# A four-layer graph network: weight products with nodes on the output partitions, 512 columns per matmul in place of 256

### Which function is being tuned?

```python
# layer 0, twice:  _rgcn, then _gate
xr = jnp.einsum('ni,rio->rno', x, W_rel)              # 3 relations, 768 x 768 each
out = x @ W_root + bias
out = out + s_r / jnp.maximum(c_r, 1.0)[:, None]      # for each relation: segment sums of xr[etype, src]
h = relu(out)
hg = jnp.einsum('bnf,gf->bng', h3, Wg[:, :F])
qg = jnp.einsum('blf,gf->blg', q, Wg[:, F:]) + bg
attn = sigmoid(hg[:, :, None, :] + qg[:, None, :, :])
qi = jnp.einsum('bnlf,blf->bnf', attn, q)
alpha = sigmoid(h3 @ Wq[:, :F].T + qi @ Wq[:, F:].T + bq)
h = alpha * tanh(qi) + (1.0 - alpha) * h3
# layers 1 and 2, each two GAT layers:
h = x @ W; al_s = (h * a_src).sum(-1); al_d = (h * a_dst).sum(-1)     # per head
alpha = segment_softmax(leaky_relu(al_s[src] + al_d[dst]))
out = segment_sum(h[src] * alpha)
# layer 3:
out = segment_sum((x @ W)[row] * norm[:, None], col) + b
```

### What was edited?

`wide` takes blocks of three row tiles with 512 columns each, two blocks for one product: a block's matmuls have 512 columns, a node tile fills a bank, and the two blocks of a pair add into the same banks. What was evicted as (two node tiles x 256 columns) is now (one node tile x 512 columns); the first node tile of a pair is announced by `nat_mm` inside the second block. A last third of 256 columns stays with `natural`. Root's weight product for an output tile is put ahead of its aggregates, and the wait for the last relation tile moves behind the first of these. In the third layer the attention terms of a tile come from two `tensor_tensor_reduce` in place of two products and a reduction. The weights are laid out on the host accordingly (`halves`); the number of blocks and of matmul columns is as before.

```diff
+        def piece(e, rest, bank):
+
+
+            c0 = e // 2 * 512
+            if e == rest:
+                return slice(0, NT), slice(c0, c0 + 256), src_natural(bank)
+            return slice(e % 2, e % 2 + 1), slice(c0, c0 + 512), ps[:, bank, :].unsqueeze(1)
+
+        def g2a_bank(e):
+
+            return (4, 5, 2, 3)[e % 4]
+
+        def piece_wait(eng, i0, n0, e, rest):
+
+            if e % 2 == 0 and e != rest:
+                eng.wait_ge(S("nat_mm"), n0 + e // 2 + 1)
+            else:
+                eng.wait_ge(S("w_used"), i0 + e + 1)
...
-                for j in range(3):
-                    sp.wait_ge(S("hg_lo"), 3 * g + j + 1)
-                    hg_rows(0, 0, slice(j * 256, (j + 1) * 256), S(f"lhs_c{j}"))
+                for j, (n, cols) in enumerate(((1, slice(0, 512)), (3, slice(512, 768)))):
+                    sp.wait_ge(S("hg_lo"), 3 * g + n)
+                    hg_rows(0, 0, cols, S(f"lhs_c{j}"))
...
-                pairs = [(t, kt) for t in range(NT) for kt in range(KT)]
+                for t in range(NT):
+                    for kt in range(KT):
+                        m = mm3(pe, ps[:, bank, t * 256:(t + 1) * 256],
+                                tuple(h[:, kt, t * P:(t + 1) * P] for h in a), tuple(q[:, kt, :] for q in wb),
+                                kt == 0, kt == KT - 1)
+                m.then_inc(S("w_used"), 1)
+
+            def wide(i, part, bank, a, fresh=None, tiles=NT):
+
+
+                w_wait(i)
+                wb = wblock(i, KT // 2, 512)
+                terms = [(t, kt) for t in range(tiles) for kt in range(3 * part, 3 * part + 3)]
                 if fresh:
-                    pairs.sort(key=lambda p: (p[1] // 2, p))
-                for n, (t, kt) in enumerate(pairs):
-                    if fresh and n % 4 == 0:
-                        pe.wait_ge(S(fresh[0]), fresh[1] + n // 4 + 1)
-
-                    m = mm3(pe, ps[:, bank, t * 256:(t + 1) * 256],
-                            tuple(h[:, kt, t * P:(t + 1) * P] for h in a), tuple(q[:, kt, :] for q in wb),
-                            n == 0 or (kt == 0 and not fresh), kt == KT - 1, skip_group_check=bool(fresh))
+                    terms.sort(key=lambda p: (p[1] // 2, p))
+                seen = part
+                for t, kt in terms:
+                    if fresh and kt // 2 >= seen:
+                        seen = kt // 2 + 1
+                        pe.wait_ge(S(fresh[0]), fresh[1] + seen)
+                    m = mm3(pe, ps[:, bank + t, :], tuple(h[:, kt, t * P:(t + 1) * P] for h in a),
+                            tuple(q[:, kt % 3, :] for q in wb), kt == 0, kt == KT - 1)
+                    if kt == KT - 1 and t < tiles - 1:
+                        m.then_inc(S("nat_mm"), 1)
                 m.then_inc(S("w_used"), 1)
...
             for j in range(3):
-                i = QG + j
-                w_wait(i)
-                if j >= 2:
-                    pe.wait_ge(S("qg_lo"), j - 1)
-                wb = wblock(i, KT, 256)
-                for rt in range(QT):
-                    for kt in range(KT):
-                        m = mm3(pe, ps[:, 2 * (j % 2) + rt // 2, (rt % 2) * 256:(rt % 2) * 256 + 256],
-                                (qTH[:, kt, rt * P:(rt + 1) * P], qTL[:, kt, rt * P:(rt + 1) * P]),
-                                tuple(q[:, kt, :] for q in wb), kt == 0, kt == KT - 1)
-                m.then_inc(S("w_used"), 1)
+                if j < 2:
+                    wide(QG + j, j, 0, (qTH, qTL), tiles=QT)
+                else:
+                    w_wait(QG + 2)
+                    pe.wait_ge(S("qg_lo"), 2)
+                    wb = wblock(QG + 2, KT, 256)
+                    for rt in range(QT):
+                        for kt in range(KT):
+                            m = mm3(pe, ps[:, rt // 2, (rt % 2) * 256:(rt % 2) * 256 + 256],
+                                    (qTH[:, kt, rt * P:(rt + 1) * P], qTL[:, kt, rt * P:(rt + 1) * P]),
+                                    tuple(q[:, kt, :] for q in wb), kt == 0, kt == KT - 1)
+                    m.then_inc(S("w_used"), 1)
...
                     if g == 0 and j in (0, 2):
-                        pe.wait_ge(S("qg_lo"), 2 + j // 2)
-                    if j >= 4:
-                        pe.wait_ge(S("rel_lo"), 9 * g + j - 3)
-                    natural(REL[g] + j, rel_bank(g, j), ht, ("hn_lo", 0) if g and j == 0 else None)
-                pe.wait_ge(S("rel_lo"), 9 * (g + 1))
+                        pe.wait_ge(S("qg_lo"), (4, 5)[j // 2])
+                    if j >= 4 and j % 2 == 0:
+                        pe.wait_ge(S("rel_lo"), 9 * g + j - (2 if j < 8 else 3))
+                    if j < 8:
+                        wide(REL[g] + j, j % 2, (j // 2 + 1 - g) % 2 * 2, ht, ("hn_lo", 0) if g and j < 2 else None)
+                    else:
+                        natural(REL[g] + j, 2 - 2 * g, ht)
+                pe.wait_ge(S("rel_lo"), 9 * (g + 1) - 1)
                 for j in range(3):
                     i = ROOT[g] + j
                     w_wait(i)
@@ -520,19 +555,22 @@
                         if ot >= 4:
                             pe.wait_ge(S("root_sum"), KT * g + ot - 3)
                         dst = banks(root_bank(ot), 2)
+                        for kt in range(KT):
+                            mm3(pe, dst[:, R * N:(R + 1) * N], tuple(q[:, kt, o * P:(o + 1) * P] for q in wb),
+                                tuple(h[:, kt, :] for h in ht), kt == 0, kt == KT - 1)
+                        if ot == 0:
+                            pe.wait_ge(S("rel_lo"), 9 * (g + 1))
                         for r in range(R):
                             for st in range(NT):
                                 c0 = r * D + ot * P
                                 for k, xr in enumerate((xrH, xrL)):
-                                    pe.matmul(dst[:, r * N:(r + 1) * N], xr[:, st, c0:c0 + P], cr[:, st, r, :],
-                                              start=st == 0 and k == 0, stop=st == NT - 1 and k == 1)
-                        for kt in range(KT):
-                            m = mm3(pe, dst[:, R * N:(R + 1) * N], tuple(q[:, kt, o * P:(o + 1) * P] for q in wb),
-                                    tuple(h[:, kt, :] for h in ht), kt == 0, kt == KT - 1)
+                                    m = pe.matmul(dst[:, r * N:(r + 1) * N], xr[:, st, c0:c0 + P], cr[:, st, r, :],
+                                                  start=st == 0 and k == 0, stop=st == NT - 1 and k == 1)
                         m.then_inc(S("root_mm" if o == 0 else "w_used"), 1)
-                pe.wait_ge(S("h2_ready"), 3 * g + 2)
-                for j in range(3):
-                    natural(HG[g] + j, 4 + j, (h2H, h2L), None if j else ("h2_ready", 3 * g))
+                pe.wait_ge(S("root_sum"), KT * g + 3)
+                for j in range(2):
+                    wide(HG[g] + j, j, 4, (h2H, h2L), ("h2_ready", 3 * g))
+                natural(HG[g] + 2, 6, (h2H, h2L))
...
             transposes(1)
-            for j in range(3):
-                natural(G1A + j, j, hT[1], None if j else ("lnL", 3))
+            for j in range(2):
+                wide(G1A + j, j, 3, hT[1], ("lnL", 3))
+            natural(G1A + 2, 2, hT[1])
             attention_N("r0 r1 r2 r3 t0 t1 o0 t2 o1 t3 o2 t4 o3 t5 o4 t6 o5 g0 t7 o6 o7")
             units_1()
             attention_1(1)
 
             transposes(2)
             for j in range(8):
-                if j >= 4:
-                    pe.wait_ge(S("gh_free"), j - 3)
-                natural(G2A + j, j % 4, hT[1], None if j else ("lnL", 6))
+                if j >= 4 and j % 2 == 0:
+                    pe.wait_ge(S("gh_free"), j - 2)
+                wide(G2A + j, j % 2, g2a_bank(j // 2 * 2), hT[1], ("lnL", 6) if j < 2 else None)
             pe.wait_ge(S("zsel_ready"), 1)
             attention_T(2, H2, 2, 2, P, 4, (0, 0, 0, 0),
                         "d2 f0 d3 f0 s0 f0 s1 o0 z0 s2 o1 s3 o2 z1 o3")
@@ -832,8 +872,9 @@
             attention_1(3)
 
             transposes(3)
-            for j in range(3):
-                natural(GCN + j, j, hT[1], None if j else ("lnL", 9))
+            for j in range(2):
+                wide(GCN + j, j, 3, hT[1], ("lnL", 9))
+            natural(GCN + 2, 0, hT[1])
...
-                    act.wait_ge(S("w_used"), REL[g] + j + 1)
-                    act.copy(xrH[:, :, j * 256:(j + 1) * 256],
-                             src_natural(rel_bank(g, j))).then_inc(S("rel_hi"), 1)
-                    split_hi(REL[g] + j + 3)
+                    if j % 2 == 0 and j < 8:
+                        act.wait_ge(S("w_used"), REL[g] + j + 1)
+                        split_hi(REL[g] + j + 3)
+                    piece_wait(act, REL[g], NAT_REL[g], j, 8)
+                    t, cs, src = piece(j, 8, (j + 2 - 2 * g) % 4)
+                    act.copy(xrH[:, t, cs], src).then_inc(S("rel_hi"), 1)
+                    if j % 2 or j == 8:
+                        split_hi(REL[g] + j + 3)
```

(179 more changed lines are left out.)

12 lines of the change are left out of this document (6 added, 6 removed).

### Where does the old version spend its time?

How to read it: one execution, slowest core, us unless ns; L and a number is a source line. 1 busy time by engine, 2 the same in 40 slices (tenths; PEclk the granted TensorE clock), 3 DMA queues, 4 the chain that set the end, 5 groups by cost and what they waited for, 6 DMA issues and landing times.

```text
span 795.0 us, 13675 instructions
## 1 busy us (share of the span) xinstructions
PE 721.6 (91%) x5029; PEld 633.9 (80%) x5035; DVE 535.9 (67%) x847; ACT 444.1 (56%) x577; POOL 475.2 (60%) x268
## 2 busy tenths in 40 slices
PE   7999999889999999998899999896959999897987
PEld 3579999857777789998677777796859699697966
DVE  7971256589999943128399999735686767786463
ACT  3942542488998945432699899643434244373321
POOL 0003783679999967873699999875502258248700
PEclk9999999999999999999999999997979999999898
DMA  8031453432133024552412211336300525103201
GB/s 333 1 120 62 142 194 120 108 84 49 41 79 120 1 81 159 199 186 83 129 41 63 57 40 40 139 140 239 100 20 35 191 101 195 45 2 125 75 20 40
DMA packets 19636, 79.45 MB, mean 100 GB/s; under 512 B 3584, under 2 KB 4480, under 8 KB 19328
## 3 DMA queue, kind: packets, MB, share of 16 engines
q1 hardware_dynamic: 18304, 72.70, 28.2%
q10 hardware_dynamic: 1280, 6.03, 1.9%
HBM read 65.35 MB, written 0.79 MB: 83 GB/s over the span
## 4 chain that ended last, share of the span: by engine, by line
PE 59%; DVE 24%; issue 6%; POOL 5%; ACT 4%; DMA 1%; SPq 0%; DVEq 0%; ACTq 0%; POOLq 0%
PE ps L291 11%; PE ps L293 11%; PE ps L292 11%; PE ps L548 8%; PE ps L564 6%; DVE prod L1434 5%; POOL fold L1200 3%; PE ps L450 2%; ACT ps L962 2%; DVE ru L1742 2%; DVE h2H L1288 1%; PE ps L573 1%; DVE upd L1377 1%; PE ps L451 1%; PE ps L787 1%
## 5 line engine op out<-in xcount | busy, mean ns | idle before, releaser
L1184 POOL TENSOR_TENSOR wL<-wraw,wH 128x1536 fp32r<-128x1536 f32 x67 | 235.9, 3524 | 227.3 <-ACT wH L860 227.0
L1200 POOL TENSOR_TENSOR fold<-prod 128x512 f32<-128x512 f32 x176 | 219.5, 1279 | 21.3 <-PE ps L564 14.0
L1434 DVE TENSOR_TENSOR prod<-ps,qT 128x1024 f32<-128x1024 f32 x192 | 223.6, 1218 | 12.8 <-PE ps L564 8.1
L962 ACT ACTIVATE ps<-ps,bcol 128x1024 f32<-128x1024 f32 x192 | 204.8, 1089 | 20.9 <-PE ps L548 20.4
L548 PE MATMUL ps<-sel,lhs 128*128 128x512 f32 x384 | 139.6, 447 | 17.3 <-DVE prod L1434 12.8
L860 ACT CAST wH<-wraw 128x1536 fp32r<-128x1536 f32 x70 | 103.4, 1479 | 48.1 <-PE ps L293 47.5
L291 PE MATMUL ps<-wH,hTH 128*128 128x256 f32 x384 | 110.0, 286 | 3.6 <-DVE hTL L1284 2.8
L564 PE MATMUL ps<-eye,fold 128*128 128x128 f32 x704 | 108.2, 277 | 2.5 <-POOL fold L1200 2.2
L293 PE MATMUL ps<-wH,hTL 128*128 128x256 f32 x384 | 109.5, 285 | 0.0
L292 PE MATMUL ps<-wL,hTH 128*128 128x256 f32 x384 | 109.5, 285 | 0.0
L564 PEld LDWEIGHTS ps<-eye,fold 128*128 128x128 f32 x704 | 88.4, 147 | 20.8 <-POOL fold L1200 2.1
(11 more groups left out here) (241 smaller groups left out, 1475.8 us busy)
## 6 DMA issues: line engine op xcount, KB each, us to landing
wraw<-in_weights SPq DMA_DIRECT2D x70, 768.0 KB, 4.3
lhs<-qgH SPq DMA_DIRECT2D x32, 96.0 KB, 2.8
lhs<-qgL SPq DMA_DIRECT2D x32, 96.0 KB, 2.4
lhs<-hgH SPq DMA_DIRECT2D x14, 192.0 KB, 2.7
lhs<-hgL SPq DMA_DIRECT2D x14, 192.0 KB, 3.2
arow<-in_att ACTq DMA_DIRECT2D x3, 768.0 KB, 5.7
arow<-in_att ACTq DMA_DIRECT2D x1, 2048.0 KB, 7.1
qT<-in_qT SPq DMA_DIRECT2D x1, 1536.0 KB, 9.5
```

Of the source, the lines that this page charges most:

```text
L962: act.activation(z, z, ACT.Sigmoid, bias=bcol[:, 12 + ft:13 + ft]).then_inc(S("sig_ready"), 1)
L1184: pool.tensor_tensor(wL[:, i % SPL, :], wraw[:, i % RAW, :], f(wH[:, i % SPL, :]), ALU.subtract)\
L1200: pool.tensor_tensor(fold[:, k % FR, :], src[:, 0:CH // 2], src[:, CH // 2:CH], ALU.add)\
L1434: dve.tensor_tensor(prod[:, k % PR, :].rearrange("p (l n) -> p l n", n=NB), banks(2 * (k % ZR), 2).rearrange("p (l n) -> p l n", n=NB), q. ...
```

### How fast was the old version?

| | us |
|---|---|
| median of 3 runs | 796.8 (795.42 to 797.29) |
| the profiled execution | 796.84, span 795.0 |
| TensorE matmul busy | 721.6 (91%) |
| VectorE / ScalarE / GpSimd busy | 535.9 / 444.1 / 475.2 |
| share of TensorE in the chain that ended last | 59% |
| of it the three lines of `mm3` (L291 to L293) | 33% |
| mean granted clock of TensorE | 0.972 of full speed |

### What was predicted before the run?

The prediction took TensorE to set the pace where the change acts. It summed 11 us (widened products), 2.8 (root's product), 1.3 (third layer) and 0.7 (gates) to 16 us less: 781 us, range 775 to 788 us.

### Did it help?

Change in run time: -0.73%.

The changed kernel takes 789.1 us (median of 20 runs, 785.5 to 795.0), the kernel before 795.1 us in the runs beside it. The ratio is 0.9927, with a 95% interval of 0.991 to 0.9945: 5.8 us less by that ratio (the medians lie 6.1 us apart), where 16 us had been forecast. The time lies 1.1 us above the upper end of the forecast's range.

A forecast was written before the change was run, and what follows sets the result against it.

The forecast's parts named there:

- the price of a 512-column matmul: In TensorE's widened weight products: 0.22 us against 0.24 us for two of 256 columns, 0.7 us a pair, 11 us over 15.5 pairs.
- root's product ahead: In the relational layers: root's product before the aggregates covers both waits for the relation tiles' low part, 2.8 us together.
- GpSimd can follow: In the weight splits: GpSimd's 3.51 us low split could follow TensorE's pace down to about 3.6 us a block.
- the gates: At the starts of both gates: nothing for the node product's two widened pairs, 0.7 us for the shorter way in.
- the third layer's tail: In the last tile's attention terms on VectorE: two fused multiply-and-reduce passes and one small reduction fewer, 1.3 us less.
- The strongest way to a slower kernel: At pair ends: paired evictions put VectorE behind, banks and splits late, 1.2 us lost in each of 18 pairs, 802 us; slower 0.04.

### Why was the prediction wrong in size?

**The cause of the gain.** The time fell by 5.8 us (ratio 0.9927, 0.991 to 0.9945), and it comes in two parts of about the same size. With only root's product put ahead of the aggregates the kernel took 0.9963 (0.9943 to 0.9984) of its time before, 2.9 us less; with only the widened products, and the earlier start of the gate's product that comes with them, it took 0.9971 (0.9955 to 0.9987), 2.3 us less. The direction was right; the forecast gain of 16 us was not.

**The step that failed: the price of a 512-column matmul.** The prediction took 0.22 us for it, against 0.24 us for two of 256 columns, and so 0.7 us for each pair of weight blocks and 11 us in all. In the trace after, these matmuls start 0.232 us apart. A pair of blocks saves 36 x 0.008 = 0.29 us, not 0.7 us. The row that it went by said as much: ten fillers in 2.44 us, less the tail of about 0.4 us that the last one shows, are nine distances of 0.227 us, and the prediction rounded this down to 0.22. A difference of two near numbers was taken from a rounded one. Even 0.227 would have been short of the 0.232 us that the product's own matmuls take; the fillers were a near row, not the same one. Of 15.5 pairs at 0.29 us, 4.5 us were to be had. In the relational bodies that size is seen: the relational product of the first body takes 37.6 us in place of 38.8 us from its first start to its last, 1.15 us for four pairs, 0.29 us each. (In the second body it is 1.85 us: there a wait of 0.87 us for the low part of the layer's input went too, which the prediction had not counted.) In the third layer's product the 256-column matmuls had started 0.119 us apart (34.26 us for 288) and the whole product went from 34.3 to 33.5 us: 0.18 us a pair.

By the Trainium skill, "TensorE: Matmul & The Clock Gate", section "Back-to-back issue gap", a lone gap at full clock is the columns over 2.4 GHz plus 2.5 ns; by estimate from this formula that is 0.216 us for 512 columns and 0.109 us for 256. The bf16 matmuls of the edge counts start 0.217 and 0.109 us apart in the trace before, so they agree; the fp32r ones, at 0.232 and 0.120 us, do not, and the measurement decides.

**Right: root's product ahead.** It was to cover the two waits of 1.4 us for the low part of the last relation tile. They are gone from the trace (2.8 to 0.0 us), and the part alone brought 2.9 us.

**Right: GpSimd can follow.** Its split of 3.5 us stayed under the new pace of 36 x 0.232 / 2 = 4.2 us a block; evictions in pairs held nothing up. The one new wait for a split is in the gate's node product, 0.70 us ahead of its third block in each body, and behind it TensorE had the rows to wait for anyway.

**Half right: the gates.** Nothing was counted for the two widened pairs of the gate's node product, because the copied rows set the gate's start. That holds: TensorE's wait for them rose from 2.2 to 7.6 us. What the prediction did not see is how much was swallowed. The product got 4.3 us shorter over both gates, of which the wider matmuls are 0.6 us: most of the rest is that it starts on the first two tiles of root's result and not on the first four (7.0 us of waiting for VectorE's splits became 2.4 us), and that in the first gate it no longer runs at half clock after such a wait. But 0.7 us was counted for a shorter way into the gates, and the gates took back instead: from the sums of root to the first matmul of the gate, the lead over the kernel before fell from 3.2 to 2.9 us in the first body and from 6.1 to 5.2 us in the second, 1.2 us lost where 0.7 us had been counted as gained. What holds the rows is an order in the issuing queue. They stand behind a weight load that waits for GpSimd's split of a block, and this waits for VectorE's last sum. With the rows issued ahead of that load the changed kernel took 780.5 us, 0.9832 (0.9807 to 0.9857) of the kernel before, 7.5 us less than the change alone (roughly 5 to 10 us by the intervals); the same edit in the kernel before gave 0.9988 (0.996 to 1.0016). So about half of what the change can give in this kernel (7.5 us, less the 1 us that early rows bring alone, beside 5.8 us) was made in the gate's product and lost in waiting.

The longer wait is followed by slower matmuls, but these cost little. The granted clock by stretches of after (us; busy us and instructions of TensorE, its weight loads, VectorE, ScalarE, GpSimd; granted clock; share of DMA time; GB/s):

```profile
153.00:158.00 5.00, 0.70 (x7) 0.52 (x5) 0.69 (x1) 1.96 (x2) 2.92 (x1) 0.82 0.70 152
158.00:166.00 8.00, 7.18 (x17) 4.60 (x18) 5.46 (x5) 6.14 (x6) 3.74 (x3) 0.50 0.33 86
```

Before, in the 4.2 us from the gate's first matmul on, it was full:

```profile
160.80:165.00 4.20, 2.33 (x8) 1.34 (x8) 2.31 (x3) 3.80 (x5) 1.00 (x1) 1.00 0.54 118
```

After TensorE had stood still for 4.3 us (3.3 us in the second body), the chip granted it 0.5 of full speed, 1.2 GHz, and the gate's first six matmuls took 2.90 us; after 1.5 and 0.7 us of standing still they took 1.62 us, and with the rows early 1.53 us. But the gate as a whole, from its first matmul to the first one of the product behind it, took 123.5 and 122.5 us in the changed kernel, 123.2 and 123.0 us before, and 124.2 us twice with the rows early. (The kernel before had its stretches at 0.5 later in the gates, from 166 and from 395 us on.) So of the slower first matmuls 0.3 us at most is left at the end of the first gate and nothing at the end of the second. With the widened products alone the second gate took 124.8 us at a mean clock of 0.95; whether other executions of the changed kernel lose like that is not shown. The means of the granted clock over all runs do not settle it either. In one session they are 0.975 for the kernel before (23 runs), 0.972 with the widened products alone, 0.978 with the rows early (6 runs), but also 0.973 with root's product alone, which waits 1.7 us for the rows over both gates; the changed kernel's 20 runs, at 0.970, are from another session.

**The terms together.** Of the 10 us by which the forecast gain was too high, the matmul's price is 6.5 us (4.5 in place of 11), the gates are 1.9 us (1.2 lost in place of 0.7 gained) and the third layer's tail is 0.9 us (0.4 in place of 1.3). With 2.8 us for root's product the corrected sum is 6.5 us, beside 5.8 us measured. The two traces show a lead of 7.7 us in the third layer, about 2 us more than the medians; that difference is not explained, and no run isolates it.

**Too large: the third layer's tail.** The attention terms did get shorter on VectorE, and 1.3 us was counted. Two things stood behind them. Thirteen filler matmuls (2.95 us) now outlast the terms; with eight of them the cast that follows came 0.8 us sooner after the weight matmuls. And then a scaling of 128 x 8 numbers on VectorE lasted until GpSimd had ended a weight split: it ended at 669.52 us, the split at 669.48 us, and with fewer fillers at 669.70 and 669.68 us. Of 1.3 us the later steps show about 0.4 us: the next stage's lead is 7.7 us where the last weight matmul had 7.3 us.

**The strongest way to a slower kernel** was that paired evictions let VectorE fall behind and cost 1.2 us a pair. It did not occur: TensorE waits for no bank in the relational products of the trace after, and their blocks follow each other at 0.232 us a matmul.

### What carries over to other kernels?

A saving of a few per cent per instruction is a difference of two measured distances. Take both from dense stretches of the same data type, over many starts and to three digits, before multiplying it by hundreds. When a product ahead of a transfer ends sooner, follow the transfer's release back through the issuing queue: a load that stands ahead of it in program order and waits for something else can hold it, and here moving that one load was worth about as much again as the whole change (7.5 us beside 5.8 us). Letting a product start on the first pieces of its input can be worth more than a faster instruction: in the gate's product 7.0 us of waiting became 2.4 us, beside 0.6 us for the wider matmuls. And where one engine's tail is trimmed, look at what runs beside it and ends last, fillers included.

### What did the runs show of the hardware?

- fp32r matmuls with a full stationary load start 0.120 us apart at 256 columns and 0.232 us at 512 at the full clock, bf16 ones 0.109 and 0.217 us. At the low clock (1.2 GHz) fp32r ones start 0.213 us apart at 256 columns (before) and 0.426 us at 512 (after, both at the start of the second layer's product); there the wider matmul has nothing to save.
- After 3.3 and 4.3 us of standing still TensorE went on at half of its clock, after 0.7 and 1.5 us at the gate's start it did not. After 3.14 us, ahead of the gate's product before, both occurred: in the first body it started at the full clock and fell to 0.5 a good 1 us later (256-column matmuls 0.213 us apart up to 149 us), in the second it stayed at 1.0. The Trainium skill says in "Advanced Engine Details and Errata", section "Clock Domains", that the array's clock is gated to 1.2 GHz when idle; the stretches after the longest waits here agree.
- A VectorE operation from SBUF to SBUF can last until a running GpSimd operation ends: 128 x 8 numbers took 0.47, 1.54 and 2.31 us in three kernels, ending within 0.04 us of GpSimd's split each time (before: 676.78 and 676.75 us). The same is seen in the casts of root's result ahead of the gate's product: with no GpSimd operation running the cast takes 0.43 us, under a split 3.53 us, ending 0.29 us behind it. "SBUF — State Buffer" in the Trainium skill, section "SBUF: two separate sides", describes a port pair that the two engines hold in turn for a whole instruction; these ends agree with it. VectorE's timeline of after, under a split (136.93 + 3.50 = 140.43 us) and without one:

```profile
137.19 3.53 DVE L1353 CAST h2H<-hnat 128x512 fp32r<-128x512 f32 x1
...
144.16 0.43 DVE L1353 CAST h2H<-hnat 128x512 fp32r<-128x512 f32 x1 [0.58 <-ACT hnat L993]
```
